# The first weights of the MLP stage loaded by halves, its rows turned without waiting for small loads, and the second KAN group's rows turned and scaled inside the first group

## The chip, the cores and the metric

The kernel runs on one core of one Trainium2 chip. The metric is the device time of one execution in microseconds (us). Three executions of the kernel before gave 2188.38, 2188.98 and 2185.10 us, so its median is 2188.38 us.

## The reference, cut to what matters

A decoder layer in float32: `x` is 4 sequences of 512 rows of 256 values. Self-attention and cross-attention come first and are untouched by the change. The last sub-layer is a mixture of eight experts, four MLPs and four KANs:

```
h   = layernorm(x)                                  # 2048 rows of 256
w   = top-2 of softmax(h @ gate_W), normed          # two experts a row, weights w
mlp = gelu(h @ mlp_W1[e] + mlp_b1[e]) @ mlp_W2[e] + mlp_b2[e]      # e = 0..3, width 1024
h0  = layernorm(h) * kan_ln_g0[e] + kan_ln_b0[e]
z   = rswaf(h0) @ kan_sl_W0[e] + kan_sl_b0[e]        # rswaf(v) = 1 - tanh((v - grid) / 2)^2, 8 grid points
h1  = layernorm(z) * kan_ln_g1[e] + kan_ln_b1[e]
kan = rswaf(h1) @ kan_sl_W1[e] + kan_sl_b1[e]
out = x + sum over the eight experts of w[e] * expert[e]
```

## The kernel before, in words

The program is a chain of blocks. In a block each engine has its own list of instructions and waits on semaphores; between blocks all engines meet. The attention blocks end at about 804.8 us of the profiled execution. The block of `mlp_experts` (line 1513) follows and ends at about 1245.4 us; the block of `kan_experts` (line 1823) runs from there to the end.

Matmuls keep float32 precision by splitting each operand into a high part (rounded to fp32r) and a low part (the rest), and adding three products.

**The MLP block.** It runs 16 turns, an expert and a sequence each, expert by expert; every MLP expert is computed for all rows. The first four turns (expert 0) also carry the router of the same sequence: its stages are strung between the chunks of the turn by the tables `TENSOR_AT`, `SCALAR_AT` and `VECTOR_AT`. A turn has 8 chunks of 128 hidden columns. For chunk f, TensorE does `up` (6 matmuls of 512 columns, line 1645) as soon as the first-layer weights of f are split (`w1_ready`), ScalarE the gelu (line 1703), VectorE the split of the hidden values (lines 1732, 1734), and TensorE two chunks later `down` (12 matmuls of 256 columns, line 1657), which needs `w2_ready`. At f = 3 it does `down(0)` and `down(1)`.

What comes ahead of the first `up` is a chain: 8 transposes of the normed rows on TensorE (`h_transposes`, line 1149), two copies on ScalarE (lines 1178, 1179), the low part on VectorE (`low_part`, line 1199), which lets TensorE go on (`split_ready`). VectorE then takes statistics of x (lines 1205 and 57 to 64) before it splits the first hidden chunk. TensorE stands ahead of those transposes at `pe.wait_ge(router.weights_in, 16 * 4)`: four small loads, of the gate, of two biases (`bias8`) and of `sums`, must have landed.

SyncE issues all loads, in the order written: the first-layer weights of expert 0 (two loads of 512 KB, line 1558), its second-layer weights (1 MB, line 1562), the gate (line 1136), the two `bias8` loads, `sums`, `mlp_b1` (4096 values of 4 bytes each, line 1568, for which ScalarE waits ahead of the first gelu), then a store of 8.7 MB that clears the list of KAN rows (line 1339), one that clears the spare rows of the output (line 1570), KAN parameters, and from line 1476 on the KAN weights in pieces, which GpSimd cuts into high and low parts (lines 1507, 1510) and SyncE stores again (line 1483).

GpSimd splits the MLP weights in `split_weights`: for expert 0 the first four chunks of layer one as soon as `w1_in` says that both loads have landed, then, after `w2_in`, in turn a chunk of layer one and a chunk of layer two. A chunk is two instructions (lines 1601, 1604). After that it makes the low part of the rows of sequence 1, 2 and 3 (line 1199), each once TensorE and ScalarE have come that far, and cuts KAN pieces in between.

**The KAN block.** Rows are gathered by expert into 19 groups of 256. A group passes a first layer of U0 = 4 units and a second layer of U1 = 8 units. For a unit ScalarE makes tanh and square, VectorE splits (`basis`, lines 2073, 2076), TensorE multiplies (`products`, line 1999, 24 matmuls). Ahead of a group's first layer stand: the rows' load (`take`, line 1899), 4 transposes on TensorE (`h0_transposes`, line 2010) and gain and shift on VectorE (`h0_affine`, line 2085), whose end (`a0_ready`) starts the tanh. After the first layer VectorE empties the banks (`evacuate`, line 2105). From the third group on, transposes and affine of a group lie inside the second layer of an earlier one. For group 1 they don't: TensorE turns its rows only after the whole first layer of group 0, and VectorE runs `h0_affine(1)` after `evacuate(0)`. SyncE issues the weights of group 0's units 2 and 3, then the weights of group 1's unit 0, which wait until unit 0 of group 0 is used, and only then `take(1)`.

## Time and profile before

| what | value |
|---|---|
| median of three executions | 2188.38 us |
| the profiled execution, its own time | 2188.7 us |
| its span in the trace | 2186.9 us |
| TensorE busy | 2000.8 us, 91% of the span |
| VectorE, ScalarE, GpSimd busy | 66%, 51%, 28% |
| granted TensorE clock, mean of the span | 0.967 |
| chain that ended last | PE 26%, DMA 5%, DVE 4%, issue 2%, ACT 1% of the span |

Busy times are of matmuls (PE) and other data instructions; TensorE's clock is given as the share of full speed that was granted (1.00 is 2.4 GHz, 0.50 is 1.2 GHz). A line such as "X <- Y: 13.9" says that X's engine sat idle for 13.9 us until Y was done; where several semaphores were awaited, the one that came last is named. All times of rows are in us from the start of the span.

### The profile page before, as it was taken

To read this page: it belongs to the slowest core of one execution; us is meant where nothing else is said; L and a number is where in the kernel's file an instruction comes from. 1 tells how busy PE (TensorE), PEld (TensorE's weight loads), DVE (VectorE), ACT (ScalarE), POOL (GpSimd) and SP (SyncE) were. 2 spreads that over 40 slices of the span, in tenths; PEclk is the share of its full clock that TensorE was granted. 3 is DMA by queue.
4 is the path that set the end of the run, shared out by engine and by line. 5 is a ranking of instruction groups with operands and counts; after the bars stand their busy time and mean duration, and the time that the engine had idled before them with its cause. 6 is when DMAs were issued, how large, how long until landed. Compare 5 with 4: busy or idle time off the path is not lost. (4 is left out here: it accounts for less than half of the span.)

```text
span 2186.9 us, 36859 instructions
## 1 busy us (share of the span) xinstructions
PE 2000.8 (91%) x11576; PEld 1547.7 (71%) x11576; DVE 1453.2 (66%) x3006; ACT 1124.2 (51%) x1610; POOL 619.1 (28%) x614
## 2 busy tenths in 40 slices
PE   4898898799999968899999889999999999999997
PEld 2454454445445537788888778889888989888887
DVE  8767667666666646776576546667766767766774
ACT  4667676466667633322222334556545656545553
POOL 3465465322303014276877100000100000110001
PEclk9999999799999988999999999999999999999998
DMA  3354345100000029345375699999989999998963
GB/s 124 116 173 141 134 149 192 58 10 20 30 0 0 0 57 284 90 128 181 124 232 162 236 384 383 362 372 375 355 347 369 376 372 374 367 357 350 375 245 107
DMA packets 160125, 465.48 MB, mean 213 GB/s; under 512 B 23780, under 2 KB 94179, under 8 KB 130737
## 3 DMA queue, kind: packets, MB, share of 16 engines
q1 hardware_dynamic: 153040, 457.42, 55.8%
q0 software_dynamic: 7008, 7.18, 1.8%
q8 instruction: 31, 0.51, 0.1%
q14 instruction: 46, 0.37, 0.1%
HBM read 379.12 MB, written 87.56 MB: 213 GB/s over the span
## 5 line engine op out<-in xcount | busy, mean ns | idle before, releaser
L1999 PE MATMUL psum<-k_w,k_basis_h 128*128 128x256 f32 (+1 forms) x3040 | 637.8, 308 | 16.5 <-DVE k_basis_l L2076 16.1
L1999 PEld LDWEIGHTS psum<-k_w,k_basis_h 128*128 128x128 f32 x3040 | 494.5, 192 | 50.0 <-DVE k_basis_l L2076 20.2
L1999 PE MATMUL psum<-k_w,k_basis_l 128*128 128x256 f32 (+1 forms) x1520 | 464.4, 306 | 0.0
L1968 ACT ACTIVATE k_square<-k_a,marks 128x1024 f32<-128x1024 f32 x152 | 173.7, 1143 | 387.8 <-DVE k_a L2095 299.1
L1946 POOL DMA_INDIRECT out<-k_Y,k_token x38 | 67.7, 1781 | 902.7 <-DVE k_Y L2143 815.7
L1999 PEld LDWEIGHTS psum<-k_w,k_basis_l 128*128 128x128 f32 x1520 | 292.0, 192 | 12.1
L2076 DVE SCALAR_TENSOR_TENSOR k_basis_l<-k_square,k_basis_h 128x1024 fp32r<-128x1024 f32 x228 | 279.6, 1226 | 7.8
L850 DVE CUSTOM_DVE_ANT_0 psum<-psum,x_mask_bias 128x512 f32<-128x512 f32 x256 | 176.8, 700 | 112.3 <-PE psum L598 92.2
L1971 ACT ACTIVATE k_square<-k_square 128x1024 f32<-128x1024 f32 x228 | 241.8, 1061 | 7.2
L1703 ACT ACTIVATE m_hidden<-psum,m_b 128x512 f32<-128x512 f32 x128 | 88.2, 689 | 280.7 <-PE psum L1645 273.0
L853 DVE TENSOR_REDUCE s_neg_max<-psum 128x1 f32<-128x512 f32 x256 | 168.5, 684 | 79.8 <-PE psum L598 79.3
L2073 DVE TENSOR_SCALAR k_basis_h<-k_square 128x1024 fp32r<-128x1024 f32 x228 | 157.7, 692 | 90.5 <-ACT k_square L1971 81.1
L1999 PE MATMUL psum<-first_w,k_basis_h 128*128 128x512 f32 x608 | 193.4, 399 | 13.1 <-DVE k_basis_l L2076 13.1
L1510 POOL TENSOR_TENSOR c_low<-c_raw,c_high 128x512 fp32r<-128x512 f32 x128 | 169.3, 1323 | 23.5 <-POOL c_high L1507 21.5
L1732 DVE CAST m_hid_h<-m_hidden 128x512 fp32r<-128x512 f32 x128 | 81.7, 638 | 122.2 <-ACT m_hidden L1703 120.1
L748 ACT ACTIVATE x_probsT<-psum 128x512 f32<-128x512 f32 x256 | 140.1, 602 | 42.2 <-PE psum L613 39.6
L748 ACT ACTIVATE s_probsT<-psum 128x512 f32<-128x512 f32 x256 | 136.6, 609 | 30.6 <-PE psum L610 30.0
L1657 PE MATMUL psum<-m_w_h,m_hid_h 128*128 128x256 f32 x512 | 147.3, 288 | 5.3 <-DVE X L1742 5.3
L1657 PE MATMUL psum<-m_w_h,m_hid_l 128*128 128x256 f32 x512 | 146.8, 287 | 0.0
L1657 PE MATMUL psum<-m_w_l,m_hid_h 128*128 128x256 f32 x512 | 146.7, 287 | 0.0
L598 PE MATMUL psum<-KT,s_QT 128*128 128x512 f32 x256 | 115.4, 453 | 30.5 <-DVE s_neg_max L853 22.7
L1999 PEld LDWEIGHTS psum<-first_w,k_basis_h 128*128 128x128 f32 x608 | 114.1, 190 | 40.4 <-issue 13.6
(331 smaller groups left out, 3807.2 us busy)
## 6 DMA issues: line engine op xcount, KB each, us to landing
k_w<-w_split SPq DMA_DIRECT2D x152, 1024.0 KB, 8.3
first_w<-w_split SPq DMA_DIRECT2D x38, 2048.0 KB, 7.9
k_w<-w_split SPq DMA_DIRECT2D x38, 2048.0 KB, 10.6
c_raw<-in_kan_sl_W SPq DMA_DIRECT2D x128, 256.0 KB, 4.2
w_split<-c_high SPq DMA_DIRECT2D x128, 256.0 KB, 2.7
w_split<-c_low SPq DMA_DIRECT2D x128, 256.0 KB, 3.1
listed<-d_blank SPq DMA_DIRECT2D x1, 8712.0 KB, 32.0
first_taken<-listed SPq DMA_DIRECT2D x19, 264.0 KB, 2.7
```

The lines of the kernel that those rows point to most:

```text
L598: pe.matmul(psum[:, S_BANK + s % 2, :], QT[:, h // 2, t * P:(t + 1) * P], KT[:, h, :], start=True, stop=True).then_inc(scores_ready, 1)
L748: act.activation(probsT[:, t % 2, 2 * (u % 2) + i, :], psum[:, C_BANK + c % 3, :], ACT.Exp).then_inc(probs_ready, 1)
L850: ins = dve.tensor_tensor_reduce(out=bank, in0=bank, in1=mask_bias[:, t, :], scale=-1.0, scalar=3e38, op0=ALU.add, op1=ALU.min, accum_out=out)
L853: ins = dve.tensor_reduce(out, bank, AX_X, ALU.max, negate=True)
L1510: pool.tensor_tensor(low, raw, high.bitcast(F32), ALU.subtract).then_inc(self.low_ready, 1)
L1657: ins = pe.matmul(out, hid[:, f % 4, at], w[:, f, :],  start=(f == 0 and i == 0 and t % 2 == 0), stop=(f == FC - 1 and i == 2), skip_group ...
L1703: act.activation(hidden[:, f % 2, :], psum[:, f % UP_BANKS, :], ACT.Gelu, bias=b1[:, bass.ds(e, 1), f]).then_inc(gelu_ready, 1)
L1968: ins = act.activation(s, a1[:], ACT.Tanh, bias=const["grid"][:, u:u + 1])
L1971: act.activation(s, s, ACT.Square).then_inc(square_ready, 1)
L1999: ins = pe.matmul(o, x[:, r, q, at], w[:, part, q, :], start=(first and q == 0 and i == 0 and opens), stop=(last and q == 3 and i == 2), s ...
L2073: dve.tensor_scalar(basis_h[:, r], s, -1.0, None, ALU.add).then_inc(basis_high, 1)
L2076: dve.scalar_tensor_tensor(low, wide, 1.0, high.bitcast(F32), ALU.subtract, ALU.subtract).then_inc(basis_ready, 1)
```

## The change

In the MLP block the first-layer weights of expert 0 are loaded in two halves (chunks 0 to 3, then 4 to 7), with a semaphore `w1_first` for the first. The gate and `mlp_b1` are now issued between the halves, ahead of the second half and of the second-layer weights. TensorE no longer waits for the four small loads ahead of its first transposes; it waits for the gate ahead of the stage "logits" (after chunk 0) and for the other three ahead of "biases" (after chunk 4). GpSimd starts on `w1_first` and waits for the rest after four chunks.

In the KAN block `take(1)` is issued ahead of the weights of group 1, the transposes of group 1 stand after unit 2 of group 0's first layer, and `h0_affine(1)` stands ahead of `evacuate(0)`.

```diff
@@ router
+    def load_gate(sp):
+        with nc.allow_non_contiguous_dma(reason="the gate, once"):
+            sp.dma_start(gate[:], dram["gate_W"].rearrange("(c p) e -> p c e", p=P)).then_inc(gate_in, 16)
+
     def load(sp):
-        with nc.allow_non_contiguous_dma(reason="the gate, once"):
-            sp.dma_start(gate[:], dram["gate_W"].rearrange("(c p) e -> p c e", p=P)).then_inc(weights_in, 16)
         sp.dma_start(bias8[0:E, :], dram["mlp_b2"]).then_inc(weights_in, 16)
         sp.dma_start(bias8[E:N8, :], dram["kan_sl_b1"]).then_inc(weights_in, 16)
@@ MLP block, SyncE
                     for c in range(KC):
-                        sp.dma_start(raw[:, 0].rearrange("p f (c n) -> p f c n", c=KC)[:, :, c, :],
-                                     w1[e, c]).then_inc(w1_in, 16)
+                        fs = slice(0 if e else FC // 2, FC)
+                        sp.dma_start(raw[:, 0].rearrange("p f (c n) -> p f c n", c=KC)[:, fs, c, :],
+                                     w1[e, c][:, fs]).then_inc(w1_in, 16)
...
+                for c in range(KC):
+                    sp.dma_start(raw[:, 0].rearrange("p f (c n) -> p f c n", c=KC)[:, 0:FC // 2, c, :],
+                                 w1[0, c][:, 0:FC // 2]).then_inc(w1_first, 16)
+                router.load_gate(sp)
+                with nc.allow_non_contiguous_dma(reason="4096 bias values, once"):
+                    sp.dma_start(b1[:], dram["mlp_b1"].rearrange("e (f p) -> p e f", p=P)).then_inc(b1_in, 16)
                 fetch(0)
                 router.load(sp)
                 dispatch.load_sums(sp)
-                with nc.allow_non_contiguous_dma(reason="4096 bias values, once"):
-                    sp.dma_start(b1[:], dram["mlp_b1"].rearrange("e (f p) -> p e f", p=P)).then_inc(b1_in, 16)
@@ MLP block, GpSimd
                     ahead = 0 if e else FC // 2
-                    pool.wait_ge(w1_in, (e + 1) * 16 * KC)
+                    if ahead:
+                        pool.wait_ge(w1_first, 16 * KC)
                     for f in range(ahead):
                         split_chunk(0, f)
+                    pool.wait_ge(w1_in, (e + 1) * 16 * KC)
                     pool.wait_ge(w2_in, (e + 1) * 16)
@@ MLP block, TensorE
                         if route and TENSOR_AT[f] and stages[TENSOR_AT[f]]:
+                            if isinstance(turn, int) and turn == 0 and TENSOR_AT[f] == "logits":
+                                pe.wait_ge(router.gate_in, 16)
+                            if isinstance(turn, int) and turn == 0 and TENSOR_AT[f] == "biases":
+                                pe.wait_ge(router.weights_in, 16 * 3)
                             stages[TENSOR_AT[f]]()
...
-                pe.wait_ge(router.weights_in, 16 * 4)
                 router.tensor(pe, 0)["transposes"]()
@@ KAN block, SyncE
                 def body(turn):
                     e = entry(1, turn, 0, E - 1)
-                    fetch0(turn, 0, e)
-                    take(turn)
+                    if isinstance(turn, int):
+                        take(turn)
+                        fetch0(turn, 0, e)
+                    else:
+                        fetch0(turn, 0, e)
+                        take(turn)
@@ KAN block, TensorE
                         if u == 1 and not (isinstance(turn, int) and turn == 0):
                             h1_transposes(turn - 1)
+                        if u == U0 - 2 and isinstance(turn, int) and turn == 0:
+                            h0_transposes(1)
...
                 first_layer(0)
-                h0_transposes(1)
                 first_layer(1)
@@ KAN block, VectorE
+                h0_affine(1, expert(1))
                 evacuate(0, expert(0))
-                h0_affine(1, expert(1))
                 body(1, second=True)
```

## Rows read from the trace of the kernel before

**Rows 1.** Stretches: start:end, length, busy by engine (instructions), PEclk, DMA share, GB/s

```profile
805.00:817.00 12.00, 0.00 (x0) 0.00 (x0) 0.57 (x3) 0.00 (x0) 3.58 (x7) 0.56 0.82 188
...
857.20:861.00 3.80, 3.71 (x12) 3.11 (x13) 1.16 (x3) 0.83 (x2) 3.43 (x4) 0.55 1.13 314
...
1246.00:1285.00 39.00, 25.65 (x106) 20.60 (x107) 13.38 (x18) 14.38 (x19) 0.00 (x0) 0.81 0.89 350
...
1378.00:2160.00 782.00, 771.01 (x4940) 695.88 (x4941) 546.00 (x967) 435.71 (x462) 61.38 (x34) 1.00 0.89 350
```

**Rows 2.** Waits from 800 to 860 us: who waited for what, total, times, longest

```profile
POOL m_w_h L1601 <- DMA m_raw<-in_mlp_W: 36.3, 1, 36.3
...
PE psum L1149 <- DMA d_sums<-in_sums: 13.9, 1, 13.9
```

**Rows 3.** TensorE in time, 801 to 836 us: start, length, what [idle before <-releaser]

```profile
817.01 1.97 PE L1149 MATMUL psum<-ident,early 128*128 128x128 f32 x8 [13.89 <-DMA d_sums<-in_sums]
...
822.61 0.80 PE L1645 MATMUL psum<-hT_h,m_w_h 128*128 128x512 f32 x1 [3.63 <-DVE hT_l L1199]
...
835.16 0.28 PE L1657 MATMUL psum<-m_w_h,m_hid_h 128*128 128x256 f32 x1
```

**Rows 4.** The DMA issues of SyncE in order of time, 805 to 818 us

```profile
805.24 1.36 SPq L1558 DMA_DIRECT2D m_raw<-in_mlp_W  x2
...
807.49 3.69 SPq L1136 DMA_DIRECT2D r_gate<-in_gate_W  x1
...
812.71 0.43 SPq L1568 DMA_DIRECT2D m_b<-in_mlp_b  x1
```

**Rows 5.** DMA issues at 805, 975 and 812 us: count, KB each, us to landing

```profile
m_raw<-in_mlp_W SPq DMA_DIRECT2D x1, 512.0 KB, 4.0
...
m_raw<-in_mlp_W SPq DMA_DIRECT2D x1, 1024.0 KB, 8.7
...
m_b<-in_mlp_b SPq DMA_DIRECT2D x1, 16.0 KB, 5.5
```

**Rows 6.** DMA packets of all queues from 815 to 818 us

```profile
DMA packets 3361, 0.12 MB, mean 40 GB/s; under 512 B 3259, under 2 KB 3361, under 8 KB 3361
```

**Rows 7.** VectorE and ScalarE in order of time, 803 to 836 us

```profile
805.53 0.14 DVE L1343 MEMSET rows<- 128x96 f32 x1 [0.78 <-PEq L400]
...
821.08 1.48 DVE L1199 TENSOR_TENSOR hT_l<-r_hT,hT_h 128x1024 fp32r<-128x1024 f32 x1 [14.94 <-ACT r_hT L1179]
...
834.16 0.69 DVE L1734 TENSOR_TENSOR m_hid_l<-m_hidden,m_hid_h 128x512 fp32r<-128x512 f32 x1
...
825.62 1.28 ACT L1703 ACT_TABLE_LOAD   x1 [4.68 <-PE psum L1645]
```

**Rows 8.** GpSimd in order of time, 805 to 893 us

```profile
813.17 0.41 POOL L1601 TENSOR_SCALAR m_w_h<-m_raw 128x256 fp32r<-128x256 f32 x1 [36.28 <-DMA m_raw<-in_mlp_W]
...
817.90 0.41 POOL L1601 TENSOR_SCALAR m_w_h<-m_raw 128x256 fp32r<-128x256 f32 x1
...
892.97 2.35 POOL L1199 TENSOR_TENSOR hT_l<-r_hT,hT_h 128x1024 fp32r<-128x1024 f32 x1 [17.93 <-ACT r_hT L1179]
```

**Rows 9.** KAN entry, TensorE in order of time, 1270 to 1285 us

```profile
1271.81 0.61 PE L1999 MATMUL psum<-k_w,k_basis_h 128*128 128x512 f32 x2
...
1277.26 0.60 PE L2010 MATMUL psum<-ident,first_taken 128*128 128x128 f32 x4
...
1284.36 1.19 PE L1999 MATMUL psum<-first_w,k_basis_h 128*128 128x512 f32 x2 [6.50 <-DVE k_basis_l L2076]
```

**Rows 10.** KAN entry, VectorE in order of time, 1262 to 1284 us

```profile
1277.58 1.29 DVE L2105 SCALAR_TENSOR_TENSOR k_Z<-psum,k_bias 128x512 f32<-128x512 f32 x2 [14.60 <-PE psum L1999]
...
1278.78 0.99 DVE L2085 TENSOR_SCALAR k_a<-psum,k_affine 128x256 f32<-128x256 f32 x2
...
1282.99 1.23 DVE L2076 SCALAR_TENSOR_TENSOR k_basis_l<-k_square,k_basis_h 128x1024 fp32r<-128x1024 f32 x1
```

**Rows 11.** KAN entry, DMA issues of SyncE, 1244 to 1262 us, landing as in rows 5

```profile
k_w<-w_split SPq DMA_DIRECT2D x2, 2048.0 KB, 9.9
```

More of the change, by code:

```diff
@@ L1123, in make_router @@
     sharesT = sb("sharesT", [N8, TT, P])
-    weights_in, step = sem("weights_in"), sem("step")
+    weights_in, gate_in, step = sem("weights_in"), sem("gate_in"), sem("step")
     h_ready, h0_ready, hT_psum, hT_ready = sem("h_ready"), sem("h0_ready"), sem("hT_psum"), sem("hT_ready")
@@ L1294, in make_router @@
     made = Router()
+    made.load_gate, made.gate_in = load_gate, gate_in
     made.load, made.tensor, made.scalar, made.vector = load, tensor, scalar, vector
@@ L1540, in mlp_experts @@
         hid_h, hid_l = sb("hid_h", [P, 4, S], F32R), sb("hid_l", [P, 4, S], F32R)
-        b1_in, w1_in, w2_in = sem("b1_in"), sem("w1_in"), sem("w2_in")
+        b1_in, w1_first, w1_in, w2_in = sem("b1_in"), sem("w1_first"), sem("w1_in"), sem("w2_in")
         high_ready, w1_ready, w2_ready = sem("high_ready"), sem("w1_ready"), sem("w2_ready")
```

## The prediction, made before the changed kernel was run

> **What bounds the kernel now.** I read the profile in the order in which it narrows: the stretches (busy time and clock per piece of the span), the waits of the pieces where TensorE is not full, and then each engine in order of time there. The stretches show two holes at the seams of the blocks and none behind them [rows 1]: from 805 to 817 us TensorE does nothing; from 1246 to 1285 us, the entry of the KAN block, it is busy for 25.65 of 39 us; from 1378 to 2160 us for 771 of 782 us at full clock. In the long KAN part TensorE is the bound, so time won at its entry should reach the end of the program.
>
> The waits name the first hole [rows 2]: TensorE's transposes wait 13.9 us for a small load, the last of four, though what they read was made in the block before; GpSimd waits until 813.17 for the first weights [rows 8]. The second hole is 6.5 us of waiting for the first basis of group 1 [rows 9].
>
> **The first hole: start of the chain.** The transposes start at 817.01 [rows 3]. Without the small loads they need the start of the block and VectorE's increment of `h_ready`, ahead of its memset at 805.53 [rows 7]. I take 805.6: 11.4 us earlier. The chain behind is all engines' own work (transposes, copies, low part until 821.08 + 1.48 = 822.56, `up(0)` at 822.61 [rows 3, 7]) and moves along: low part done at 811.2. If the transposes find the clock still high, their 1.97 us [rows 3] shrink by up to 0.9.
>
> **Does GpSimd have chunk 0 by then?** Four chunks took 813.17 to 817.90, 1.18 each [rows 8]. The first half is 2 x 256 KB, as many bytes as the first old load, which landed 4.0 us after 805.24, at 809.2, with others sharing the queue [rows 4, 5]. Its second load is issued half a microsecond later, so about 810.0, chunk 0 at 811.2: level with the low part. Bounds: 809.2 below; above, the old arrival of both loads, 813.17, as if the small packets behind them shared their engines, which puts `up(0)` at 814.35 and leaves 8.3 us. I take 811.3, nearest to the row of equal bytes: **gain 11.3 us at `up(0)`**.
>
> **The loads that are moved.** The gate (8 KB) and `mlp_b1` now stand ahead of 0.5 MB of layer one and the 1 MB of layer two. `mlp_b1` is 4096 values of 4 bytes. Between 815 and 818 us, where it was served, 3259 packets under 512 B moved and the engines carried 40 GB/s [rows 6]: it occupies them for some 3 to 4 us. Issued at 812.71, it landed at 818.2 [rows 4, 5]. Also, the gate's issue took 3.69 us behind 2 MB of weights [rows 4]: SyncE is held while the queue is full, so the second half may be held behind `mlp_b1`.
> New times: halves issued by 806.2, gate and `mlp_b1` by about 807.1, landed by 807.1 + 5.5 = 812.6, or by 815 with the held issue; the first gelu needs `mlp_b1` only after `up(0)`, 811.3 + (825.62 - 822.61) = 814.3, and its result only when VectorE's statistics are through at about 817.4, so up to about 1 us of lateness costs nothing. The gate is needed at 814, no sooner.
> Second half and layer two: held until about 811.8 (`mlp_b1` issue end + 4.7, the time from its old issue end, 813.15, until large packets ran again). The layer-two load is then issued at 813.1. The one at 975 us, behind 1 MB of layer one in an empty queue, landed after 8.7 us [rows 5]; with half of that ahead, 0.5 MB less at 188 to 350 GB/s [rows 1] takes 1.5 to 2.8 us off; I take 1.8, so landed at 820.0. Bounds: 818, if SyncE is not held; 821.8, if it takes the full 8.7.
> When is it needed? `down(0)` ran at 835.16, 12.55 us after `up(0)` [rows 3], hence at 823.9, and `down(1)` 1.4 us later, at 825.3. GpSimd has chunk 0 of layer two 2 x 1.18 after the landing L and chunk 1 4 x 1.18 = 4.7 after: the second decides, L must be 820.6 or sooner. From 820.6 on each microsecond costs one. My 820.0 costs nothing, the upper bound 1.2 us. The other cover of `down(0)` is VectorE's chain to hidden chunk 1, at 834.16 + 0.69 before [rows 7], which moves with the low part: it would be there at 823.5, so a faster clock on the `up`s cannot bring the downs forward much.
> The three waits that replace the one: behind the gate wait stand all later matmuls of the turn, but it is met at 812 to 814; the wait for biases comes at about 832, long after those 3 small loads.
>
> The Trainium skill ("DMA: Bandwidth & Descriptors", Rules for kernel authors) says that a pattern whose last dimension isn't contiguous becomes one descriptor per element; that speaks against putting `mlp_b1` ahead of the weights. Rows 6 agree, with some 3259 tiny packets in 3 us. The same page (Anatomy of one DMA) gives about 2.0 us fixed per transfer beside its bytes; by that the first half would be there at about 809 (an estimate from the page), 1 us sooner than by the rows.
>
> **Does the gain survive the MLP block?** Its later pieces hang on the start through TensorE. The exception is what SyncE issues at its own pace: the 8.7 MB store still holds the KAN pieces until about 850 us. GpSimd cuts five of them after its low part for sequence 1, then waits 17.93 us for the next sequence, until 892.97 [rows 8]. If TensorE comes 11.3 us sooner, GpSimd still has 6.6 us left, even if none of its cuts moves. So the 11.3 goes through, save what the clock makes of it: after a stall of 1.9 us at 855.4 the granted clock fell, 0.55 over the next 3.8 us [rows 1]; such spells in the four routed turns may shift by 1 to 2 us either way.
>
> **The second hole.** Before: last product of unit 3 just ahead of the transposes at 1277.26; evacuation 1277.58, affine at 1278.78 for 0.99, tanh and square, basis high, basis low from 1282.99 for 1.23, first matmul 1284.36 [rows 9, 10]. After: the transposes (0.60 us [rows 9]) run after unit 2, about 1271.8, and push unit 3's end and the evacuation by 0.6 to 1278.2. Affine, tanh and square lie beside unit 3's 5.6 us. On the path stay the evacuation (1.29), basis high (0.73, from the 2.0 us of both) and basis low (1.23): 1278.2 + 1.29 + 0.73 + 1.23 + 0.14 (the old distance to the matmul) = 1281.6. **Gain 1284.36 - 1281.6 = 2.8 us.** What is late next is this evacuation plus split, 3.4 us, a gap in which the clock may fall as before; if it doesn't, up to 1.6 us more. `take(1)` now has 4 MB of weights ahead of it in the queue: they landed after 9.9 us [rows 11], so by about 1258, and the rows 2 to 3 us later, against a need at 1271.8: hidden by 10 us. Without the cover each microsecond past 1271.8 would stall TensorE with unit 3 behind it. The full TensorE after 1378 [rows 1] passes the 2.8 on.
>
> **Sum.** 11.3 + 2.8 = 14.1 us. The profiled execution took 2188.7 us (span 2186.9), 0.3 over the median; 2188.7 - 14.1 = 2174.6, as a median of runs **2174.3 us**. The bounds: low side 8.3 - 1.2 + 2.8 - 1 = 9 us gained, 2179.4; high side 12.2 + 2.8 + 1.6 + 1.5 = 18 us, 2170.3. This kernel's runs tell no change from a change of 0.2%, 4.4 us.
>
> **Rivals.**
> (A) *The weights become the wait.* Layer one's first half or layer two comes late, so that TensorE stands at `up(0)` or `down(1)` of turn 0. For it: GpSimd has only 0.6 us in hand at `down(1)`, and rows 6. Against: all bytes wanted by then were served by 818 before, with `mlp_b1` among them. By the bounds above 3 to 6 us are lost: 2177.3 to 2180.3.
> (B) *The start gain is swallowed in the MLP block* by GpSimd's cuts or by clock spells, and only the KAN entry pays: 2.8 us and a little, 2183 to 2186. Against it stand the 17.93 us of slack.
> (C) *The KAN edit does nothing*, since the rows of group 1 come late or the evacuation holds the same path: 11.3 alone, 2177.1. Against it: tanh and square, 2.4 us, plainly leave the path.
> (D) *Slower.* The 4096 tiny packets hold the queue's head: everything behind `mlp_b1` waits, GpSimd has no second half, and `down(1)` of turn 0 comes late. It becomes a loss when layer two lands after 820.6 + 14.1 = 834.7; the packets would then hold the queue for 18 us, not 4. At 840 the time is 2193.7. Rows 6 speak plainly against it.
> (E) *More than forecast:* the shorter idle times keep the clock at its high level at both seams, 16 to 18 us gained: about 2171.
>
> **How the numbers follow.** Forecast (13 to 15.5 us gained) 0.55, A 0.17, B 0.06, C 0.07, D 0.03, E 0.12. The range takes in the forecast, E and most of A and C: 2170.0 to 2179.5, some 0.85 of the chance. Faster by over 0.2%: all but D and part of B, 0.94; within it 0.04 (B's weak end); slower 0.02 (the part of D beyond 0.2%).
>
> **What would show it.** Right: transposes near 805.6 without a wait for a DMA; `up(0)` at 811 to 812; GpSimd's next wait, for layer two, ending at 818 to 821.8 and TensorE not waiting for a split chunk; the MLP block ending near 1234; at the KAN entry a wait for the basis of 3.4 us instead of 6.5; the rest of the span unchanged in length. Wrong: a wait for GpSimd in turn 0, or an MLP block that ends less than 9 us earlier.

## The result, and the profile after

The changed kernel took 2177.1 us (median of 6 runs, 2174.3 to 2183.3), the kernel before, in the same six rounds, 2187.5 us (2184.7 to 2189.0). The ratio is 0.9961, 95% interval 0.9952 to 0.9971: faster by 8.5 us (6.3 to 10.5), where the two medians lie 10.4 us apart. Forecast were a gain of 14.1 us and a time of 2174.3 us. The range of the time, 2170.0 to 2179.5, holds the result; the gain lies below the 9 us that the prediction had worked out as its low side. In five more rounds the changed kernel gave 2177.05 us at a ratio of 0.9957 (0.9944 to 0.9970).

The profiled execution took 2177.0 us. The head of its page, with the stretches that answer to [rows 1] (start:end, length, busy time by engine with instructions, granted clock, DMA share, GB/s):

```profile
span 2175.2 us, 36830 instructions
PE 2000.0 (92%) x11543; PEld 1549.2 (71%) x11576; DVE 1457.3 (67%) x3006; ACT 1123.7 (52%) x1610; POOL 618.5 (28%) x614
...
804.00:817.00 13.00, 8.00 (x31) 6.99 (x32) 7.97 (x26) 5.31 (x6) 4.75 (x8) 0.54 0.82 190
...
1239.00:1278.00 39.00, 29.25 (x113) 23.09 (x113) 17.10 (x29) 18.59 (x24) 0.00 (x0) 0.81 0.91 347
1340.00:1352.00 12.00, 5.47 (x17) 4.06 (x16) 4.64 (x10) 2.73 (x3) 0.00 (x0) 0.72 0.79 288
1352.00:2152.00 800.00, 789.90 (x5112) 715.77 (x5111) 561.33 (x987) 451.02 (x477) 60.22 (x34) 1.00 0.89 352
```

TensorE is busy for 8.00 of the first 13 us of the MLP block, where it did nothing for 12; at the KAN entry it is busy for 29.25 of 39 us instead of 25.65. The third stretch, 1340 to 1352, is a hole that the prediction didn't look at. (A granted clock of 1.00 is 2.4 GHz, 0.50 is 1.2 GHz.)

**The start of the MLP block.** TensorE in order of time (start, length, what, idle before and releaser), to be read beside [rows 3], and behind them two lines of the kernel before that [rows 3] don't reach:

```profile
804.46 1.49 PE L1151 MATMUL psum<-ident,early 128*128 128x128 f32 x8 [2.33 <-DVEq L1785]
810.50 0.77 PE L1655 MATMUL psum<-hT_h,m_w_h 128*128 128x512 f32 x1 [4.54 <-POOL m_w_l L1612]
...
830.26 0.60 PE L1165 MATMUL psum<-ident,r_shares 128*8 128x128 f32 x4 [1.15 <-DVE r_shares L1283]
831.52 3.04 PE L1169 MATMUL psum<-r_bias,r_sharesT 8*128 8x256 f32 x8 [0.66 <-ACT r_sharesT L1192]
```

```profile
840.83 0.60 PE L1163 MATMUL psum<-ident,r_shares 128*8 128x128 f32 x4
842.09 2.06 PE L1167 MATMUL psum<-r_bias,r_sharesT 8*128 8x256 f32 x8 [0.67 <-ACT r_sharesT L1190]
```

These are the transposes of the routing weights ("shares") and the bias products made from them.

GpSimd in order of time, beside [rows 8]:

```profile
808.83 0.71 POOL L1609 TENSOR_SCALAR m_w_h<-m_raw 128x256 fp32r<-128x256 f32 x1 [32.14 <-DMA m_raw<-in_mlp_W]
...
817.42 0.40 POOL L1609 TENSOR_SCALAR m_w_h<-m_raw 128x256 fp32r<-128x256 f32 x1 [3.50 <-DMA m_raw<-in_mlp_W]
...
833.05 0.72 POOL L1612 TENSOR_TENSOR m_w_l<-m_raw,m_w_h 128x256 fp32r<-128x256 f32 x1
...
845.49 2.35 POOL L1201 TENSOR_TENSOR hT_l<-r_hT,hT_h 128x1024 fp32r<-128x1024 f32 x1 [11.71 <-ACT r_hT L1181]
854.39 0.62 POOL L1510 TENSOR_SCALAR c_high<-c_raw 128x512 fp32r<-128x512 f32 x1 [6.56 <-DMA c_raw<-in_kan_sl_W]
...
866.28 1.48 POOL L1513 TENSOR_TENSOR c_low<-c_raw,c_high 128x512 fp32r<-128x512 f32 x1 [0.18 <-DMA w_split<-c_low]
```

The DMA issues of SyncE, beside [rows 4]:

```profile
805.24 0.50 SPq L1136 DMA_DIRECT2D r_gate<-in_gate_W  x1
805.78 0.47 SPq L1573 DMA_DIRECT2D m_b<-in_mlp_b  x1
806.29 3.73 SPq L1562 DMA_DIRECT2D m_raw<-in_mlp_W  x2
...
812.50 26.02 SPq L1578 DMA_DIRECT2D out<-d_blank  x1
```

The transposes wait for no DMA and run in 1.49 us, not 1.97. `up(0)` comes 6.24 us after the block's first issue; before, it came 17.37 us after it. The wait ahead of it is now for GpSimd's chunk 0. The second half's issue is held for 3.73 us behind `mlp_b1`, and GpSimd stands for 3.50 us until 817.42. It then works without a stop to 833.8, and TensorE waits for no further split chunk.

**Where the time went.** This table is worked out from the timelines of each kernel's profiled execution, in us. "Start" is the first weight issue; "up(0)" is counted from it. "MLP" runs from start to VectorE's first copy of the KAN block (`k_meta`), "to evac 2" from there to the third `evacuate`, which empties group 2, "rest" to the end of the span.

```
kernel            start   up(0)    MLP    to evac 2   rest    span
before            805.2   17.37   441.0     117.4     823.3   2186.9
after             804.3    6.24   434.1     117.1     819.7   2175.2
after_again       803.8    6.13   433.5     117.4     820.9   2175.5
mlp_only          802.4    6.15   433.3     117.9     820.6   2174.3
kan_only          803.4   16.92   440.8     117.4     820.4   2182.0
kan_again         803.3   16.93   444.1     117.4     820.6   2185.4
gp_light          802.6    6.08   432.4     118.1     820.6   2173.7
gp_heavy          803.8   16.80   445.1     119.1     820.4   2188.4
```

`up(0)` gains 11.1 us, and the MLP block 6.9 to 7.7 against the one execution shown of before. The MLP block of kan_only and kan_again is that of before, and took 440.8 and 444.1 us: a block of 434 us is 7 to 10 us shorter, according to which of them it is held against. The table of turns further down narrows that. The KAN block up to group 2's evacuation gains nothing. In the six further kernels below "to evac 2" is 117.3 to 119.0 and "rest" 820.0 to 821.8, so some 2.5 us of the 3.6 between before and after in "rest" belong to the one execution shown of before, not to the change. That is how spans 11.7 us apart go with a ratio worth 8.5 us.

### The profile page after: what moved, and what is told of

Its sections match the earlier page's. It is cut to its first block and busy times, and to the rows that moved or that the text cites. A ratio compares the mean times of both kernels' runs of the same rounds, so it can differ in the third digit from the quotient of the medians.

```text
span 2175.2 us, 36830 instructions
## 1 busy us (share of the span) xinstructions
PE 2000.0 (92%) x11543; PEld 1549.2 (71%) x11576; DVE 1457.3 (67%) x3006; ACT 1123.7 (52%) x1610; POOL 618.5 (28%) x614
## 5 line engine op out<-in xcount | busy, mean ns | idle before, releaser
L1745 DVE CAST m_hid_h<-m_hidden 128x512 fp32r<-128x512 f32 x128 | 77.1, 603 | 122.4 <-ACT m_hidden L1716 120.3
L598 PE MATMUL psum<-KT,x_QT 128*128 128x512 f32 x256 | 124.3, 488 | 20.0 <-DVE x_neg_max L850 15.4
## 6 DMA issues: line engine op xcount, KB each, us to landing
k_w<-w_split SPq DMA_DIRECT2D x38, 2048.0 KB, 10.4
```

The lines of the kernel that those rows point to most:

```text
L598: pe.matmul(psum[:, S_BANK + s % 2, :], QT[:, h // 2, t * P:(t + 1) * P], KT[:, h, :], start=True, stop=True).then_inc(scores_ready, 1)
```

## The experiments

Two questions stood open: what takes back 4 of the 11 us inside the MLP block, and where the KAN entry's gain goes. Theory 1 for the first was that GpSimd's split, which hasn't moved, now runs beside VectorE's router chain.

**One part at a time.** mlp_only is the changed kernel with the KAN edits undone. kan_only and kan_again are the kernel before with the KAN edits alone:

```diff
@@ kan_only: the kernel before with
-                    fetch0(turn, 0, e)
-                    take(turn)
+                    if isinstance(turn, int):
+                        take(turn)
+                        fetch0(turn, 0, e)
...
+                        if u == U0 - 2 and isinstance(turn, int) and turn == 0:
+                            h0_transposes(1)
...
                 first_layer(0)
-                h0_transposes(1)
                 first_layer(1)
...
+                h0_affine(1, expert(1))
                 evacuate(0, expert(0))
-                h0_affine(1, expert(1))
```

> The MLP part of the change alone; the KAN part is undone. If the two parts add up (theory 1), this run keeps the MLP block's gain of 6.8 us (as the trace after shows from the block's start to its last matmul) and loses the 3.1 us of the KAN entry: 7 us below the kernel before, ratio 0.9968, and TensorE waits 6.5 us at the KAN entry. Rival: the KAN entry pays only because the block before ends sooner; then this run is as fast as the whole change, 0.996 or less.

> The KAN part alone; the MLP block is that of the kernel before. If the parts add up: 3 us below before, ratio 0.9986 (2184.5 us where before is 2187.5), a wait of 3.4 us for the first basis of group 1, and the MLP block unchanged. Rival: the 3 us are given back behind the entry, where weights come at the rate of the DMA engines: ratio 1.000.

Measured: mlp_only 2178.0 us, ratio 0.9968 (0.9956 to 0.9980); kan_only 2184.3 us, 0.9996 (0.9986 to 1.0005).

> The KAN part alone, a second time with more rounds, since its first ratio (0.9996, 0.9986 to 1.0005) held neither its 3.1 us in the trace nor nothing. Theory 1, the parts add: 0.9986 (3 us less). Rival: the entry's gain is given back by the weights' transfers further on: 1.000; then the stretch behind the entry, 902.5 us before, should be longer by 2 to 3 us in the trace.

Measured: 2188.13 us, ratio 1.0006 (0.9998 to 1.0015).

> The changed kernel once more, beside the others of this set on one chip. Both parts as in its first measurement: ratio to before 0.995 to 0.997 (8 to 9 us less), with an MLP block of 434 us and 35.0 us from the KAN block's start to the first basis product of group 1.

Measured: 2177.05 us, ratio 0.9957 (0.9944 to 0.9970). So the KAN edits alone are worth nothing within some 3 us, in two samples of opposite sign, and the MLP edits alone gain 7.0 us (4.4 to 9.6). TensorE's wait at the KAN entry is 6.50 us in mlp_only and 3.45 in kan_only and kan_again, as expected: the edit does its work there, and the gain is lost behind it.

**GpSimd's work beside the router chain.** gp_light leaves out the low part of expert 0's second-layer weights, eight GpSimd instructions of 0.73 us in the first split; TensorE multiplies by the high part again in its place (not shown in the cut), so expert 0 is less exact. gp_heavy adds seven instructions of 128x512 to the kernel before, where its router chain runs.

```diff
@@ gp_light: the changed kernel with
+                        if e == 0 and i == 1:
+                            pool.tensor_scalar(hi, raw[:, i, f], 1.0, 0.0, ALU.mult, ALU.add).then_inc(ready, 1)
+                            return
@@ gp_heavy: the kernel before with
                 split_weights(0)
+                for n in range(FILLERS):        # 7
+                    if n:
+                        pool.wait_ge(filled, n)
+                    pool.tensor_tensor(split.low[:, n % 2], ...).then_inc(filled, 1)
```

> The changed kernel, with the low part of expert 0's second-layer weights left out on GpSimd (eight instructions of 0.73 us fewer in turn 0; TensorE multiplies by the high part again in its place, as many matmuls as before, so expert 0 is less exact). Theory 1, the start's gain is eaten where GpSimd's splitting runs beside VectorE's router chain: GpSimd ends near 828 instead of 833.8, the shares of turn 0 come 1 us or more sooner, and the first routed turn keeps 11 us instead of 9.2: some 2 us less than the changed kernel, ratio to before about 0.995. Theory 2, the loss is TensorE's clock alone, whatever GpSimd does: turn 0's fifth chunk is 9.6 us early as before, ratio 0.9961.

Measured: 2175.69 us, ratio 0.9961 (0.9946 to 0.9976).

> The kernel before, with seven more instructions of 128x512 on GpSimd behind its first weight split (about 834 to 843 us), whose results nobody reads; nothing else changes. Theory 1 (GpSimd beside VectorE stretches the router chain): VectorE's small instructions between 834 and 840 us take 0.4 to 0.6 us instead of 0.17, the shares of turn 0 come 1 to 3 us later and the kernel is that much slower, up to 2190 where before is 2187.5. Theory 2 (clock alone): the chain keeps its length and the time is that of before.

Measured: 2192.45 us, ratio 1.0037 (1.0026 to 1.0049): slower than before by 8.1 us (5.7 to 10.7), more than the 1 to 3 us expected. The profiled execution, among the faster of its ten, shows 4.1 us in the MLP block and 1.7 in the KAN block up to group 2; for the rest of the 8.1 no cause was found.

The same small instructions of VectorE's chain in turn 0. First in the kernel before, where GpSimd has ended its split at 833.8:

```profile
837.46 0.17 DVE L1269 CAST r_where_f<-r_where 128x8 f32<-128x8 uint32 x1
...
838.07 0.17 DVE L1272 TENSOR_TENSOR r_pair_share<-r_best,r_pair_inv 128x8 f32<-128x8 f32 x1
...
839.60 0.22 DVE L1279 TENSOR_TENSOR r_picked<-r_picked,r_pair_share 128x64 f32<-128x64 f32 x1
```

In the changed kernel, beside GpSimd's split (and, as the last row, its longest instance in turn 1):

```profile
825.16 0.52 DVE L1271 CAST r_where_f<-r_where 128x8 f32<-128x8 uint32 x1
...
826.07 0.18 DVE L1273 RECIPROCAL r_pair_inv<-r_pair_sum 128x4 f32<-128x4 f32 x1
826.28 0.59 DVE L1274 TENSOR_TENSOR r_pair_share<-r_best,r_pair_inv 128x8 f32<-128x8 f32 x1
...
829.01 0.78 DVE L1281 TENSOR_TENSOR r_picked<-r_picked,r_pair_share 128x64 f32<-128x64 f32 x1
...
866.55 1.28 DVE L1279 TENSOR_TENSOR r_picked<-marks,r_where_f 128x64 f32<-128x64 f32 x1
```

In gp_light:

```profile
823.38 0.17 DVE L1271 CAST r_where_f<-r_where 128x8 f32<-128x8 uint32 x1
...
824.08 0.17 DVE L1274 TENSOR_TENSOR r_pair_share<-r_best,r_pair_inv 128x8 f32<-128x8 f32 x1
...
825.74 0.23 DVE L1281 TENSOR_TENSOR r_picked<-r_picked,r_pair_share 128x64 f32<-128x64 f32 x1
```

And in gp_heavy, VectorE and then TensorE:

```profile
834.00 1.08 DVE L1257 TENSOR_TENSOR r_chance<-r_expd,r_inv_total 128x32 f32<-128x32 f32 x1
...
836.71 1.66 DVE L1742 TENSOR_TENSOR m_hid_l<-m_hidden,m_hid_h 128x512 fp32r<-128x512 f32 x1
```

```profile
842.76 0.60 PE L1163 MATMUL psum<-ident,r_shares 128*8 128x128 f32 x4 [2.58 <-DVE r_shares L1281]
844.02 2.42 PE L1167 MATMUL psum<-r_bias,r_sharesT 8*128 8x256 f32 x8 [0.67 <-ACT r_sharesT L1190]
```

An instruction of 0.17 us takes 0.5 to 0.6 beside the split, one of 0.22 up to 1.28; the reciprocal, which reads one operand, stays at 0.18. The whole chain of turn 0, from the reciprocal `r_inv_total` to the end of `r_shares` (worked out from VectorE's timelines), takes 5.3 us in before, kan_only and kan_again, 8.5, 8.0 and 8.5 in after, after_again and mlp_only, 6.7 in gp_light and 8.9 in gp_heavy. The 1.28 us one ran from 866.55 to 867.83, beside GpSimd's `c_low`, 866.28 to 867.76 in the fence above. The Trainium skill ("SBUF — State Buffer", Who interferes with whom) says that a VectorE instruction with two SBUF inputs contends with a GpSimd instruction that reads SBUF, for a pair of ports that only one of them can hold at a time; this trace agrees in that pair, where the VectorE instruction ends 0.07 us after GpSimd's. The lengthened cast reads only one operand; the same section counts casts among the instructions that can take both port pairs.

The turns show what it costs (from a turn's first gelu to the next one's, worked out from ScalarE's timeline, us):

```
kernel            turn 0   turn 1   turn 2   turn 3
before             33.2     37.2     35.7     35.2
kan_only           33.1     37.5     35.6     34.9
kan_again          33.1     37.9     35.7     37.3
after              35.3     39.2     36.0     35.1
after_again        34.5     39.8     35.6     35.0
mlp_only           35.1     39.1     35.5     35.8
gp_light           33.1     39.9     35.3     36.0
gp_heavy           37.5     37.0     36.5     36.7
no_cuts            34.2     34.7     38.4     38.2
early_no_cuts      33.6     34.6     38.4     34.5
early_small        35.3     39.7     37.0     35.8
store_late         35.3     38.5     38.8     35.8
early_store_late   34.8     36.6     39.2     37.0
```

Turns 0 and 1 together take 70.4 to 71.0 us in the three kernels with the old start and 74.2 to 74.5 in the three with the new one: 3.2 to 4.1 us are lost there, and turns 2 and 3 show no loss that goes with the change. Both directions are as theory 1 has them in turn 0: less work of GpSimd there makes it 33.1 us again, without a stop of TensorE for the shares, and more work in the kernel before lengthens it by 4.3 us. The length of the MLP block hardly shows it: 432.4 us in gp_light against 434.1, 433.5 and 433.3 in the kernels with the new start. Its ratio, 0.9961 with 3 us to either side, can't show a gain of 1 to 2 us either. Its turn 1 keeps the KAN pieces and is as long as that of after_again (39.9 and 39.8 us). In both, the chain of turn 1 takes 5.8 us and TensorE has no stop for the shares, but stops 5.3 and 4.2 us for the rows of the next sequence, which VectorE makes behind it. So the cost of turn 1 isn't always in the chain itself.

**Turn 1: the KAN pieces.** GpSimd's first five pieces are held by the 8.7 MB store (the wait of 6.56 us until 854.39; the issue behind that store is held for 26.02 us above), and fall on turn 1's chain, which has come 9 us nearer. no_cuts moves those of turn 1 to turns 2 and 3:

```diff
@@ no_cuts: the changed kernel with
-                    for n in range((b - 1) * split.each // (B - 1), b * split.each // (B - 1)):
+                    for n in range(*{1: (0, 0), 2: (0, split.each // 2), 3: (split.each // 2, split.each)}[b]):
```

> The changed kernel with GpSimd's five KAN pieces of the second routed turn moved to the third and fourth (eight each instead of five and six). Theory 1: the second routed turn (first gelu of turn 1 to first gelu of turn 2), 39.2 us in the changed kernel and 37.2 before, takes 36 to 37 us, its small vector instructions none above 0.25 us behind the low part; the turns that take the pieces over get 1 to 2 us longer each, so the whole is about even. Theory 2 (clock alone): the second turn still takes 39 us.

Measured: 2179.29 us, ratio 0.9975 (0.9954 to 0.9996). Turn 1 falls from 39.2 to 34.7 us, more than expected, and turns 2 and 3 rise by 2.4 and 3.1. The cost goes with the pieces. The move brings nothing on the whole: the four turns sum to 145.5 us, to 145.6 in the changed kernel.

store_late issues the store, the spare rows' store and the KAN parameters behind the first five pieces:

```diff
@@ store_late: the changed kernel with
-                dispatch.load(sp)
-                sp.dma_start(store.summed[B * S:B * S + P, :], dispatch.blank[:, 0:D]).then_inc(summed_in, 16)
-                early.load(sp)
                 split.begin(sp)
...
             self.keep(sp, e, n)
+            if n == 4 and after_five is not None:
+                after_five()                    # the three lines above
```

> The changed kernel with the store of 8.7 MB (and the small KAN parameters behind it) issued after the first five KAN pieces instead of ahead of them. Theory 1: the five pieces are there when GpSimd has made its low part in the second routed turn, they are cut by about 862 us, ahead of the router chain on VectorE, and the turn takes 35 to 36 us instead of 39.2 while the later turns keep their 36.0 and 35.1; MLP block 431 us, ratio to before 0.995. Rival: the pieces slow VectorE wherever they lie: turn 39 us, block 434.

Measured: 2178.7 us, ratio 0.9961 (0.9948 to 0.9973). The pieces were cut between 847.0 and 862 us, as expected, and TensorE had no stop for the shares in turn 1, but the turn took 38.5 us and not 35 to 36, the later ones grew by 2.8 and 0.7, and the MLP block took 436.4 us instead of the expected 431. Theory 1 missed here; the rival (the pieces cost the same wherever they lie in the turn) comes nearer. Only taking them out of the turn shortened it.

**The small loads.** b1_behind puts `mlp_b1` behind the second-layer weights. early_small loads it and the gate in the cross-attention block instead; early_no_cuts and early_store_late combine that with the edits above.

```diff
@@ b1_behind: the changed kernel with
                 router.load_gate(sp)
-                sp.dma_start(b1[:], dram["mlp_b1"]...).then_inc(b1_in, 16)
                 fetch(0)
+                sp.dma_start(b1[:], dram["mlp_b1"]...).then_inc(b1_in, 16)
                 router.load(sp)
@@ early_small: the changed kernel with, in the cross-attention block
+                    for dst, src in ((gate[:], dram["gate_W"]...), (b1[:], dram["mlp_b1"]...)):
+                        sp.dma_start(dst, src).then_inc(const["in"], 16)
```

> The changed kernel with the load of mlp_b1 put behind the second-layer weights of expert 0; the gate stays ahead. The weights come some 3.5 us sooner (GpSimd's second wait ends near 814 instead of 13.2 us after the block's start at 817.4), but mlp_b1 lands about 5 us later, near 818, and the first gelu waits for it. Theory 1 (what counts is the router chain of turn 0, begun by the first gelus and stretched by GpSimd): the chain starts 3 to 4 us later but meets less of GpSimd's work, so the MLP block is 1 to 3 us longer than the changed kernel's 434.1 us. Rival (the tiny packets ahead of the weights are what costs): the block is 2 to 3 us shorter, 431 to 432.

Measured: 2179.72 us, ratio 0.9977 (0.9965 to 0.9988). GpSimd has its second input after a wait of 1.38 us at 814.01 instead of 3.50 at 817.42, but ScalarE's first gelu waits 1.84 us for `mlp_b1`, which lands after 9.2 us instead of 5.2. The whole is no better. As one wait was traded for another, this run doesn't say what GpSimd's 3.50 us cost.

> The changed kernel with the gate and mlp_b1 loaded in the cross-attention block, where the DMA engines idle; nothing small is ahead of the weights any more. Theory 1: the weights land 3 to 4 us sooner, GpSimd ends its split at about 26 us after the block's start instead of 29.5, and the first routed turn loses 1 us instead of 2: MLP block 433 us, ratio to before 0.9955. Rival (tiny packets are the main cause of the loss): the block takes 430 to 431, ratio 0.9945.

Measured: 2178.66 us, ratio 0.9963 (0.9951 to 0.9976). GpSimd's second wait falls to 0.54 us and its first split ends 26.6 us after the first weight issue instead of 29.5, as expected, but the chain of turn 0 still takes 8.5 us and the turn 35.3, and the MLP block 437.3 us instead of 433. GpSimd's 3.50 us weren't on the path.

> Both of the last two edits together: gate and mlp_b1 loaded in the block before, and no KAN pieces in the second routed turn. Theory 1: the effects add, turn 0 about 34 us, turn 1 about 36.5, later turns 1 to 2 us longer; MLP block 431 to 433 us, the fastest so far or level with early_small. Rival: the pieces only move the same delay to later turns, block 434.

Measured: 2179.18 us, ratio 0.9970 (0.9956 to 0.9984).

> The late store together with the gate and mlp_b1 loaded in the block before. Theory 1: GpSimd also ends its first split 3 us sooner; turn 0 34 to 35 us, turn 1 35 to 36; MLP block 430 to 431 us, ratio 0.994 to 0.995, the fastest of the set or level with store_late.

Measured: 2179.6 us, ratio 0.9967 (0.9955 to 0.9979). None of them beats the changed kernel; that `mlp_b1` stands ahead of the weights costs nothing that these runs can tell. early_store_late was expected to be the fastest, with an MLP block of 430 to 431 us; it took 437.1. early_no_cuts did reach its 431 to 433 us (431.3): its four turns sum to 141.1 us, as in the kernel before, and 9.7 us of `up(0)`'s 11.3 came through. In that one execution the block began 0.9 us later than in the changed kernel, and the KAN block up to group 2 and the rest took 4.0 us longer (119.0 and 821.8 us); in the median of its five runs nothing is left of it. Whether it is a gain is open.

**Where the KAN gain goes: read, not tried.** The traces of the runs above answer it as far as reading can. Lines of the kernel before from group 1's evacuation to group 2's, VectorE, GpSimd and TensorE in order of time. The issues on GpSimd are scatters: each adds 128 finished rows to the output by a list of row numbers (`k_token`).

```profile
1309.21 1.29 DVE L2105 SCALAR_TENSOR_TENSOR k_Z<-psum,k_bias 128x512 f32<-128x512 f32 x2 [2.56 <-PE psum L1999]
...
1343.98 1.58 POOL L1946 DMA_INDIRECT out<-k_Y,k_token  x1 [7.71 <-issue]
...
1352.98 0.17 DVE L2132 CAST k_token<-k_meta 128x2 uint32<-128x2 f32 x1 [11.23 <-DMA out<-k_Y,k_token]
...
1355.54 0.94 PE L1999 MATMUL psum<-k_w,k_basis_h 128*128 128x512 f32 x2 [4.92 <-DVE k_basis_l L2076]
...
1363.61 1.28 DVE L2105 SCALAR_TENSOR_TENSOR k_Z<-psum,k_bias 128x512 f32<-128x512 f32 x2
```

The same of kan_only, the entry's wait for the first basis of group 1 ahead of them (6.50 us in [rows 9]):

```profile
1279.48 1.19 PE L2003 MATMUL psum<-first_w,k_basis_h 128*128 128x512 f32 x2 [3.45 <-DVE k_basis_l L2081]
...
1304.22 1.29 DVE L2110 SCALAR_TENSOR_TENSOR k_Z<-psum,k_bias 128x512 f32<-128x512 f32 x2 [2.57 <-PE psum L2003]
...
1339.10 1.58 POOL L1950 DMA_INDIRECT out<-k_Y,k_token  x1 [7.83 <-issue]
...
1350.99 0.17 DVE L2137 CAST k_token<-k_meta 128x2 uint32<-128x2 f32 x1 [14.26 <-DMA out<-k_Y,k_token]
...
1353.56 1.22 PE L2003 MATMUL psum<-k_w,k_basis_h 128*128 128x512 f32 x2 [7.94 <-DVE k_basis_l L2081]
...
1361.63 1.28 DVE L2110 SCALAR_TENSOR_TENSOR k_Z<-psum,k_bias 128x512 f32<-128x512 f32 x2
```

The stretches around it, of the kernel before and of kan_only:

```profile
1345.00:1350.00 5.00, 5.00 (x24) 4.14 (x23) 0.00 (x0) 0.00 (x0) 0.56 (x1) 1.00 1.01 416
1350.00:1355.00 5.00, 0.62 (x3) 0.19 (x1) 1.84 (x5) 0.00 (x0) 0.00 (x0) 1.00 0.25 64
1355.00:1360.00 5.00, 4.46 (x13) 3.52 (x14) 2.70 (x6) 2.64 (x3) 0.00 (x0) 0.66 1.06 394
```

```profile
1340.00:1345.00 5.00, 5.00 (x24) 4.14 (x23) 0.00 (x0) 0.00 (x0) 0.68 (x1) 1.00 1.03 421
1345.00:1350.00 5.00, 0.62 (x3) 0.19 (x1) 0.00 (x0) 0.00 (x0) 0.00 (x0) 1.00 0.93 359
1350.00:1355.00 5.00, 1.44 (x3) 1.17 (x4) 3.83 (x9) 0.00 (x0) 0.00 (x0) 0.57 0.49 156
```

Inside the first layer of group 2, between units 2 and 3, VectorE writes the list of row numbers for the next scatter (`pass_on`, the CAST to `k_token`). It may do so only when both scatters of group 0 have landed. It stands 11.23 us for that before, 14.26 in kan_only; the basis of unit 3 is queued behind it on VectorE, and TensorE runs dry. Counted from the start of the block, which itself began 2.0 us earlier in kan_only, GpSimd issues the second scatter 2.9 us earlier there, and it lands no earlier at all. The table counts from the KAN block's start (VectorE's first copy), in us; the last column is TensorE's stop.

```
kernel            evac 1   2nd scatter   k_token   evac 2   TensorE's stop
                           issued        written
before             63.0       97.7        106.7     117.4        4.9
mlp_only           63.4       98.2        107.3     117.9        5.1
gp_heavy           64.6       99.3        108.5     119.1        5.1
kan_only           60.0       94.8        106.7     117.4        7.9
kan_again          60.0       94.9        106.8     117.4        7.9
after              61.1       96.0        106.5     117.1        6.5
after_again        60.1       94.9        106.8     117.4        7.8
```

Whatever the entry does, the list is written 106.5 to 108.5 us after the block's start. In both kernels the DMA engines are full (a share of 0.98 and more in every 5 us from 1300 to 1345, 403 to 444 GB/s) and fall off only over the last 2 to 3 us ahead of the scatter's landing. That the saturated engines fix this time is what these rows suggest; it was not tried. The edit that would try it moves `pass_on` of group 2 behind the next basis, or gives the list a second buffer. No run here has it.

## Why the prediction came out as it did

**Right.** The block began 1.0 us earlier than in the kernel before (804.26, not 805.24), so times are best counted from its first weight issue. The transposes started at 804.46 without a wait for a DMA (forecast 805.6) and ran in 1.49 instead of 1.97 us. `up(0)` came 6.24 us after the first issue (forecast 6.1) and gained 11.1 us against 11.3. The first half was there after 4.57 us; forecast were 4.0 to 4.8 us, and 4.8 was taken. Chunk 0 is what ended TensorE's last wait, a wait for GpSimd of 4.54 us until 810.50. GpSimd's second wait ended 13.2 us after the first issue; forecast were 14.8 and bounds of 12.8 and 16.6. SyncE was held behind `mlp_b1`, for 3.73 us, but its issue of the second-layer weights came at 810.06 and not at 813.1. No chunk was missing at `down(0)` or `down(1)`, so rivals A and D fall. E falls too: the granted clock was 0.54 in the first 13 us of the block and 0.81 over the KAN entry, as low as in [rows 1]. The KAN entry's wait was 3.45 us (3.4 forecast), TensorE's first matmul of group 1 came 3.1 us sooner (2.8 forecast).

**How much of it was luck.** The time, 2177.1 us, lies in the range, but the gain doesn't bear out the sum. Measured were 8.5 us (6.3 to 10.5) against 13 to 15.5 in the forecast and 9 as its low side, and that low side was made mostly of late weights, which didn't come. Besides, the kernel before took 2187.5 us in the rounds compared and not the 2188.4 that the range was counted from, which is worth 0.9 us. The prediction's own sign of being wrong is met: the MLP block ended, by VectorE's first copy of the KAN block, at 1238.4 instead of 1246.2 us, 7.8 us earlier and not 9 or more. By its words the other sign, a wait for GpSimd in turn 0, is met too (the 4.54 us), though the prediction had chunk 0 level with the low part.

**The first step that failed: "So the 11.3 goes through, save what the clock makes of it", "1 to 2 us either way".** The term was mis-sized. 6.9 to 7.7 us came through (three profiled executions against the one of before), so some 3.5 to 4.2 were lost, in turns 0 and 1 (+2.1 and +2.0 us in the table of turns), and that in one direction. The reckoning of slack looked only at whether GpSimd is late for its own next task: 17.93 us of slack became 11.71, and that was right. It didn't ask what GpSimd's work, which stayed in place, then runs beside. Before, the split ended at 833.8 and the router chain of turn 0 began at 834.8; now it begins at 821.6. Its instructions stretch, TensorE waits 1.15 us for the shares, where it had not waited, and the bias products take 3.04 us instead of 2.06. The granted clock is low there in both, but 0.50 over 833 to 839 us after against 0.72 over 842 to 848 before. Rival B named GpSimd's cuts and clock spells as the mechanism, at 2183 to 2186; by that mechanism a third of the gain went. gp_light and gp_heavy show the overlap's price in turn 0 both ways; no_cuts shows that of the pieces in turn 1. What they don't give is a way to have the time back that shows in the median: wherever one turn became shorter, another grew or stayed long.

**The second step that failed: "The full TensorE after 1378 [rows 1] passes the 2.8 on".** The stretches read ahead of the prediction were 1246 to 1285 and 1378 to 2160. The one between was not read, and in it, at 1350 to 1355, TensorE was busy for 0.62 of 5 us already before. The gain runs into that wait, which grows by what the entry has won (4.9 to 7.9 us in kan_only), and group 2's evacuation comes 117.4 us after the block's start in both kernels. The number is that of rival C ("the KAN edit does nothing", 2177.1 us; measured 2177.1), but by coincidence: C has the whole 11.3 us come through, and holds that the edit fails at the entry, where it did what it should.

Together: 11.1 us at `up(0)`, less about 4 in the MLP block, plus nothing from the KAN block, plus 1.0 for the block's start, which wanders by 3.5 us between kernels that are equal up to there. That makes 7 to 8 us, and 8.5 (6.3 to 10.5) were measured.

## What to carry to other kernels

When an engine's work stays in place and everything around it moves, ask not only whether it is in time for its next task but what it now runs beside: VectorE's many small instructions grew two- to sixfold beside GpSimd's. Before a gain is passed on "through a full engine", read the stretches without a gap from the place of the gain to the end; a hole of 5 us in the next group's first layer was enough to take 3 us back. Here it came from a wait for a DMA in the middle of a busy engine's list, for a buffer that wasn't needed yet. And a time inside the range says little when the kernel before has moved too: hold the gain against the sum, and each row against the term that it stands for.

## What the runs showed of the hardware that was not expected

- A VectorE instruction of 128x8 values took 0.17 us alone and 0.52 to 0.59 beside GpSimd's 128x256 ones; 128x64 values took 0.22 and up to 1.28 beside one of 128x512 (1.48 us).
- The second scatter of group 0 landed 9.0 us after its issue before and 11.9 in kan_only, with the DMA engines at a share near 1.0 for most of that time; the median of all 38 scatters is 5.5 us in both.
- Eight matmuls of 8x256 took 2.06, 3.04 and 3.78 us in three places, behind stops of TensorE of 0, 1.15 and 1.58 us for the shares. The stop alone doesn't decide it: in the kernel before they took 1.99 us behind a stop of 0.97 in turn 1, and 3.03 behind one of 0.94 in turn 2.
- One 8.7 MB store held SyncE's next issue for 26.02 us; behind 4096 values of 4 bytes it was held for 3.73.
